# Block-sparse attention layer: a maximum over two PSUM banks, scores in two banks instead of three

**Trace summary.** The page is one execution under the profiler, slowest core; times in us unless marked ns, Lnnn a source line. Parts: engine busy times, 40 slices in busy tenths (PEclk is TensorE's granted clock), DMA queues, the critical chain, the costliest instruction groups (busy, mean ns, idle before and its releaser), DMA issues. The chain is left out here.

```text
span 3266.3 us, 52620 instructions
## 1 busy us (share of the span) xinstructions
PE 3136.1 (96%) x18656; PEld 2174.2 (67%) x18656; DVE 2073.7 (63%) x5630; ACT 1352.6 (41%) x3047; POOL 1735.2 (53%) x1059
## 2 busy tenths in 40 slices
PE   7999999799999999999999999999879999999997
PEld 5888888555555555555555555555469999988886
DVE  7677765566666666666666666666435555555554
ACT  3222222156666566656666666666611111111121
POOL 2222222258887787878787878788812222222221
PEclk9999999799999999999999999999989999999998
DMA  5333332413212222222122221231152332222221
GB/s 177 117 125 126 117 110 84 124 30 81 64 34 71 73 57 59 60 68 67 51 57 67 74 64 37 68 80 38 55 186 85 88 84 78 78 78 78 78 78 39
DMA packets 214054, 260.03 MB, mean 80 GB/s; under 512 B 48160, under 2 KB 131616, under 8 KB 213792
## 3 DMA queue, kind: packets, MB, share of 16 engines
q1 hardware_dynamic: 213792, 256.68, 27.2%
HBM read 165.85 MB, written 90.24 MB: 78 GB/s over the span
## 5 line engine op out<-in xcount | busy, mean ns | idle before, releaser
L1019 ACT ACTIVATE probs<-ps_s 128x512 f32<-128x512 f32 (+3 forms) x2368 | 954.9, 500 | 472.3 <-PE ps_s L1131 466.1
L959 POOL TENSOR_TENSOR total<-total,probs 128x2048 f32<-128x2048 f32 (+6 forms) x288 | 809.4, 2811 | 33.1 <-POOL total L959 2.7
L1131 PE MATMUL ps_s<-qp,kp 97*128 97x512 f32 (+3 forms) x2368 | 778.6, 378 | 7.9 <-ACT probs L1019 3.9
L1131 PEld LDWEIGHTS ps_s<-qp,kp 97*128 97x128 f32 x2368 | 423.8, 191 | 383.9 <-ACT probs L1019 176.0
L1065 DVE CUSTOM_DVE_ANT_0 masked<-ps_d,mask_diag 128x512 bf16<-128x512 f32 (+2 forms) x678 | 427.3, 635 | 207.8 <-PE ps_d L1110 203.7
L1110 PE MATMUL ps_d<-kp,qp 96*128 96x512 f32 (+3 forms) x1360 | 514.9, 386 | 29.7 <-DMA ident_sb<-ident_dram 16.6
L1149 PE MATMUL ps_o<-probs,v_a 128*32 128x512 f32 (+6 forms) x4736 | 481.5, 494 | 21.8 <-POOL probs L935 13.1
L1068 DVE TENSOR_REDUCE part_max<-ps_d 128x1 f32<-128x512 f32 (+4 forms) x606 | 344.4, 572 | 112.2 <-PE ps_d L1110 103.5
L1345 POOL TENSOR_TENSOR rstd<-var_eps,minus_half_f 128x1 f32<-128x1 f32 x96 | 52.9, 551 | 549.9 <-DVE var_eps L1417 549.9
L1110 PEld LDWEIGHTS ps_d<-kp,qp 96*128 96x128 f32 x1360 | 260.9, 193 | 110.7 <-DVE part_max L1065 41.7
L329 POOL TENSOR_TENSOR swapped<-swapped,cos_sin 128x512 f32<-128x512 f32 x80 | 128.9, 1611 | 351.4 <-DVE swapped L418 351.4
(11 more groups left out here) (131 smaller groups left out, 5172.5 us busy)
## 6 DMA issues: line engine op xcount, KB each, us to landing
qp<-q_hi SPq DMA_DIRECT2D x128, 256.0 KB, 3.8
xin<-x_dram SPq DMA_DIRECT2D x32, 512.0 KB, 4.0
q_hi<-hi SPq DMA_DIRECT2D x64, 256.0 KB, 2.0
q_lo<-lo SPq DMA_DIRECT2D x64, 256.0 KB, 2.4
qp<-q_lo SPq DMA_DIRECT2D x64, 256.0 KB, 4.5
o_all<-o_sb SPq DMA_DIRECT2D x64, 256.0 KB, 2.2
ctx_t<-o_all SPq DMA_DIRECT2D x32, 512.0 KB, 6.2
inv<-inv_sums SPq DMA_DIRECT2D x128, 128.0 KB, 5.9
```

The lines of the kernel that those rows point to most:

```text
L959: pool.tensor_tensor(into[:, :, start:end], into[:, :, start:end], probs[gs % 4][:, :, start:end], ALU.add).then_inc(added, 1)
L1019: last = act.activation(probs[gs % 4][:, h, start:end], ps_s[tile % 3][:, start:end], ACT.Exp)
L1131: mm = pe.matmul(ps_s[tile % 3][:, start:end], kp[w // UPB % 2][0:3 * HD + 1, key * P:(key + 1) * P], qp[w % 4][0:3 * HD + 1, h, start:end ...
```

**Starting point.**

- median of three runs: 3268.46 us
- profiled execution: its time, its span: 3268.0 us, 3266.3 us
- mean granted clock of TensorE: 0.984
- PE busy over the span: 3136.1 us, 96%
- DVE busy over the span: 2073.7 us, 63%
- ACT busy over the span: 1352.6 us, 41%
- POOL busy over the span: 1735.2 us, 53%
- 1100 to 1500 us (attention): PE, DVE, ACT, POOL busy: 391.95, 271.15, 246.36, 324.13 us

**Computes.**

```
qkv = layernorm(x) @ w_qkv.T + b_qkv        # 8 groups, each 4 query heads, 1 k, 1 v, head size 32
q, k = rope(q), rope(k)
mask: block i (64 rows) sees block j if j <= i and (i-j < 16 or (j+1) % 8 == 0),
      and within a block only earlier or equal positions
scores = q @ k.T / 32, masked;  probs = softmax(scores);  ctx = probs @ v
x = x + layernorm(ctx @ w_dense.T + b_dense)
x = x + layernorm(ffn(layernorm(x)))        # base weights and 8 low-rank experts, top 2
```

**Change tried.** A maximum item was one matmul of up to 512 columns in one bank, for one head and one query tile; it is now all local keys of a query tile (up to 1,024 columns, two matmuls, two banks), reduced by one masked instruction. The edge block and the vertical block of a tile, 64 or 128 columns, are computed for the four heads into one buffer and reduced by one instruction; half of the partitions' edge results are overwritten with a memset where they don't count. The maxima have two buffers of two banks each, the scores two single banks. The mask is kept as bfloat16. The placing of the items goes by an assumed duration of each instead of their number, and the preparation of the feed-forward weights is cut into 48 jobs instead of 32, with smaller staging.

```diff
+def window_of(tile):
     end = (tile + 1) * P
+    start = max(end - LT * P, 0)
+    return start, end
+def chunk_time(unit, tl, h):
+    start, end = window_of(unit * TPG + tl)
+    return 0.3 + 0.00104 * (QPG * BLOCK * edge_blocks(unit) if h is None else end - start)
...
-    CHUNKS = [[(tl, h, c) for h in range(QPG) for tl in range(TPG)
-               for c in range(len(max_segments(u * TPG + tl)))] for u in range(UPB)]
+    CHUNKS = [[(tl, h) for tl in range(TPG) for h in (*range(QPG), *([None] if edge_blocks(u) else []))]
+              for u in range(UPB)]
-    JOBS = 4 * KC
+    JOBS = 6 * KC
...
-        ps_m = [context.ps_d[:, 0:512], context.ps_d[:, 512:1024], ps("ps_m2")[:]]
-        ps_s = [ps(f"ps_s{i}") for i in range(3)]
+        ps_m = [context.ps_d, ctx.enter_context(nc.psum_tensor("ps_m1", [P, 1024], F32))]
+        ps_s = [ps(f"ps_s{i}") for i in range(2)]
...
 def free_ring(eng, i):
-            if i >= 3:
-                what, w, c = items[i - 3]
+            if i >= 2:
+                what, w, c = items[i - 2]
...
 def maxima(w, c):                      # VectorE
+                if h is None:
+                    dve.reduce_max(of_head[:, :, tl, 1:1 + n_edge],
+                                   bank[:, 0:QPG * n_edge * BLOCK].rearrange("p (h s k) -> p h s k", h=QPG, k=BLOCK),
+                                   AX.X).then_inc(reduced, 1)
+                else:
+                    dve.tensor_tensor_reduce(masked[c % 2][:, 0:end - start], bank[:, 0:end - start],
+                                             mask[:, LT * P - (end - start):LT * P], 1.0, NEG, ALU.add, ALU.max,
+                                             part_max[:, h * TPG + tl, 0:1]).then_inc(reduced, 1)
+                    if n_edge:
+                        dve.memset(of_head[P // 2:P, :, 0:tiles, n_edge], NEG).then_inc(edges_off, 1)
...
 def chunk(w, c):                       # TensorE
+                if h is not None:
+                    for first in range(start, end, 512):
+                        last = min(first + 512, end)
+                        mm = pe.matmul(bank[:, first - start:last - start], query(h), k[0:3 * HD, first:last],
+                                       start=True, stop=True)
...
 def scores(gs, h):                     # TensorE
-                if tile >= 3:
-                    pe.wait_ge(exp_done, tile - 2)
+                if tile >= 2:
+                    pe.wait_ge(exp_done, tile - 1)
-                    mm = pe.matmul(ps_s[tile % 3][:, start:end], kp[w // UPB % 2][0:3 * HD + 1, key * P:(key + 1) * P],
+                    mm = pe.matmul(ps_s[tile % 2][:, start:end], kp[w // UPB % 2][0:3 * HD + 1, key * P:(key + 1) * P],
```

More of the change, by code:

```diff
@@ L58 @@
 CREDIT = 16
-def max_segments(tile):
+def window_of(tile):
     end = (tile + 1) * P
[L67 to L75, removed]
+    start = max(end - LT * P, 0)
+    return start, end
 def has_vertical(tile):
@@ L109, in steps_of, with edge_blocks @@
     return steps
-def bank_width(tile, seg):
-    width = max_segments(tile)[seg][1]
-    return width + BLOCK if seg == 0 and has_vertical(tile) else width
+def edge_blocks(unit):
+    tile = unit * TPG
+    return 0 if tile < LT else 1 + has_vertical(tile)
 def project(nc, x, w_qk, b_qk, w_v, b_v, rope, ident, q_hi, q_lo, k_hi, k_lo, v_out):
@@ L604, in place_maxima @@
     began = [0.0, *itertools.accumulate(times)]
-    count = [len(chunks[w % UPB]) for w in range(units)]
-    done = [0, *itertools.accumulate(count)]
+    done = [0, *itertools.accumulate(sum(chunk_time(w % UPB, *c) for c in chunks[w % UPB]) for w in range(units))]
     due = [(0.0, done[1]), (began[2] - 0.01, done[2])]
@@ L618, in place_maxima @@
     at = lambda c: next(a[0] + (b[0] - a[0]) * (c - a[1]) / (b[1] - a[1])
-                        for a, b in zip(hull, hull[1:]) if c <= b[1])
+                        for a, b in zip(hull, hull[1:]) if c <= b[1] + 1e-6)
     prelude, slots, k = [], [[] for _ in times], 0
     for w in range(units):
-        for c in range(count[w]):
-            if done[w] + c + 1 <= hull[0][1]:
+        total = done[w]
+        for c, chunk in enumerate(chunks[w % UPB]):
+            total += chunk_time(w % UPB, *chunk)
+            if total <= hull[0][1] + 1e-6:
                 prelude.append(("chunk", w, c))
             else:
-                time = at(done[w] + c + 1)
+                time = at(total)
                 while k + 1 < len(times) and began[k + 1] <= time:
@@ L630, in place_maxima @@
                 slots[k].append(("chunk", w, c))
-        if done[w + 1] <= hull[0][1]:
+        if total <= hull[0][1] + 1e-6:
             prelude.append(("row", w, 0))
@@ L718, in attend @@
         sum_sb = sb("sum_sb", [P, TG])
-        HALF_WA = WA // 2
-        staged = sb("staged", [P, HALF_WA])
-        wa_sb = [sb(f"wa_sb_{k}", [P, HALF_WA], F32R) for k in ("hi", "lo")]
+        PART_WA = WA // 4
+        staged = sb("staged", [P, 512])
+        wa_sb = [sb(f"wa_sb_{k}", [P, PART_WA], F32R) for k in ("hi", "lo")]
         idn = context.ident
-        mask_diag, mask_edge = sb("mask_diag", [P, 512]), sb("mask_edge", [P, 2 * BLOCK])
-        masked = [sb(f"masked{i}", [P, 512], BF16) for i in range(2)]
-        ps_m = [context.ps_d[:, 0:512], context.ps_d[:, 512:1024], ps("ps_m2")[:]]
-        ps_s = [ps(f"ps_s{i}") for i in range(3)]
+        mask = sb("mask", [P, LT * P], BF16)
+        masked = [sb(f"masked{i}", [P, LT * P], BF16) for i in range(2)]
+        ps_m = [context.ps_d, ctx.enter_context(nc.psum_tensor("ps_m1", [P, 1024], F32))]
+        ps_s = [ps(f"ps_s{i}") for i in range(2)]
         ps_o, ps_sum = ps("ps_o"), ps("ps_sum")
@@ L731, in attend @@
         ones_set = sem("ones_set")
+        mask_set = sem("mask_set")
         q_in = [sem(f"q_in{i}") for i in range(4)]
@@ L737, in attend @@
         reduced = sem("reduced")
+        edges_off = sem("edges_off")
         neg_done = sem("neg_done")
@@ L771, in job_parts, with job_of @@
         def job_parts(j):
-            n, kind = j // 4, j % 4
+            n, kind = j // 6, j % 6
             if kind < 2:
                 cols = slice(kind * 512, (kind + 1) * 512)
-                return (w_dense[n * P:(n + 1) * P, cols], staged[:, 0:512],
+                return (w_dense[n * P:(n + 1) * P, cols], staged[:],
                         wd[0][:, n, cols], wd[1][:, n, cols], None)
-            cols = slice((kind - 2) * HALF_WA, (kind - 1) * HALF_WA)
-            return (w_all[n * P:(n + 1) * P, cols], staged[:], wa_sb[0][:], wa_sb[1][:],
+            cols = slice((kind - 2) * PART_WA, (kind - 1) * PART_WA)
+            return (w_all[n * P:(n + 1) * P, cols], staged[:, 0:PART_WA], wa_sb[0][:], wa_sb[1][:],
                     [wa[k][n, :, cols] for k in range(2)])
         def kept_before(j):
-            return (j // 4 * 2 + max(j % 4 - 2, 0)) * 32
+            return (j // 6 * 4 + max(j % 6 - 2, 0)) * 32
+        def job_of(w):
+            return w // UPB * 3 + w % UPB - 1 if w % UPB else None
         def job_at(k):
-            w = unit_of[k]
-            return w // 2 if w % 2 == 1 and w // 2 < JOBS and k == phase0[w] + 1 else None
+            return job_of(unit_of[k]) if k == phase0[unit_of[k]] + 1 else None
         @block.sync
@@ L845, in _ @@
             load_q(0)
-            sp.dma_start(mask_diag[:], masks[:, 0:512]).then_inc(consts_in, 16)
-            sp.dma_start(mask_edge[:], masks[:, 512:512 + 2 * BLOCK]).then_inc(consts_in, 16)
+            sp.dma_start(probs[3][:, 0:2, :].rearrange("p h s -> p (h s)"), masks).then_inc(consts_in, 16)
             sp.dma_start(idn[:], ident).then_inc(consts_in, 16)
@@ L890, in _ @@
                     store_sum(w - 1)
[L891 to L894, removed]
+                if i == len(PHASES[w % UPB]) - 1 and job_of(w) is not None:
+                    keep_split(job_of(w))
+                    if job_of(w) + 1 < JOBS:
+                        stage_weights(job_of(w) + 1)
             store_o(UNITS - 1)
@@ L899, in _ @@
             sp.wait_ge(sum_stored, UNITS * 64)
-            sp.wait_ge(wa_stored, 2 * KC * 32)
+            sp.wait_ge(wa_stored, 4 * KC * 32)
         @block.gpsimd
@@ L983, in row @@
                     act.wait_ge(row_in[w % 2], w // 2 * 16)
-                act.activation(max_row[w % 2][:], ps_m[number["row", w, 0] % 3][0:QPG * TPG, 0:P], ACT.Copy
+                act.activation(max_row[w % 2][:], ps_m[number["row", w, 0] % 2][0:QPG * TPG, 0:P], ACT.Copy
                                ).then_inc(row_done, 1)
@@ L1018, in exponents @@
                 for key, start, mid, end in pieces:
-                    last = act.activation(probs[gs % 4][:, h, start:end], ps_s[tile % 3][:, start:end], ACT.Exp)
+                    last = act.activation(probs[gs % 4][:, h, start:end], ps_s[tile % 2][:, start:end], ACT.Exp)
                 last.then_inc(exp_done, 1)
@@ L1046, in _ @@
         def _(dve):
-            dve.wait_ge(consts_in, 48)
+            dve.wait_ge(consts_in, 32)
```

(55 more changed lines are left out.)

**Forecast.** TensorE was taken to set the attention stage's pace, with two score banks making it wait for exponentials. Terms of 145, 20 and 35 us, less under 10 us, gave about +190 us: 3455 us forecast, range 3350 to 3530.

**Outcome.** Run time went up by 6.2%.

The kernel after takes 3473.49 us (median of 4 runs, 3470.59 to 3477.38), the kernel before in the same comparison 3269.16 us: a ratio of 1.0625, 95% interval [1.0607, 1.0644], or 204 us more. The profiled execution has a span of 3470.3 us.

The account below looks back on a forecast made before the run.

Parts of the forecast that it names:

- TensorE's work does not change: Attention stage: TensorE issues the same matmuls over the same columns, two to an item instead of one.
- the removed waits are small: Attention stage: TensorE's waits for maxima are 2.2 us in the cited rows; fewer VectorE waits give back under 10 us.
- The loss in one slot: Attention scores: with two banks, tile h+2 waits for tile h's exponential; usually 0.45 to 0.5 us lost per slot.
- The spacing of 0.52 us: Full attention slot: the four exponentials are spaced 0.52 us, so the first ends at 1.20 us, the second at 1.71.
- 0.6 us for a slot with two maximum items: Full attention slot: third score waits from 0.92 to about 1.25 us, fourth from 1.48 to about 1.76; 0.6 us lost.
- 0.45 to 0.5: Attention slots: usual loss in us per slot, with 1,152 maximum items on 496 slots, 2.3 each.
- The order as a part of it: Attention slot with two maximum items: order score, score, item, score, score, item makes third and fourth scores wait, losing 0.6 us.
- The sum: Whole kernel: score waits, copies and maximum buffers, less fewer VectorE waits, add about 190 us.
- 145 us for full slots: Attention stage: about 300 full slots, each usually losing 0.45 to 0.5 us to score waits, cost 145 us.
- 20 us for slots whose tiles are in two pieces: Attention stage: 96 such slots issue scores more slowly and lose an estimated 0.2 us each, 20 us.
- The 35 us set aside for ScalarE's copies and the two maximum buffers: Attention stage: ScalarE copies between exponentials, and VectorE holding one of two maximum buffers, may add 35 us.

**Why the prediction was right.**

**Main cause.** The change takes a PSUM bank from the score tiles, three to two, and TensorE, which sets the pace of the attention stage, then waits for exponentials. The whole change cost 204 us (3269 to 3473 us). The kernel after has no bank to spare, so a third score bank was won by leaving out the softmax sums; leaving them out with two score banks took 3471.6 us, within 2 us of the kernel after, and with the third bank 3294.7 us, 177 us less. With one score bank taken from the kernel before, and nothing else changed, the time rose from 3269.3 to 3379.8 us.

**TensorE's work does not change, and the removed waits are small: right.** Both profiles have 18,656 matmuls. VectorE needs 1.22 us for 1,024 columns where 1.2 was estimated, and got 71 us less busy without any gain.

**The loss in one slot: right for the full slots.** The prediction laid the score starts out from three rows: exponential 0.59 us after its score, 0.52 us apart, 607 ns long, and so the third score at about 1.25 us instead of 0.92, and the fourth at about 1.76. In the 303 full slots of the kernel after that can be told apart, the median is 1.27 us for the third and 1.76 us for the fourth; with two score banks in the kernel before it is 1.27 and 1.83 us. The spacing of 0.52 us was misread, as a row of four lasting 2.06 us divided by four; as one of the four lasts 0.61 us, they start 0.48 us apart. It changed little, since the first exponential began 0.62 us after its score in the kernel after (1508.44 to 1509.06 us). The forecast of 0.6 us for a slot with two maximum items was somewhat high: with the third bank the fourth score starts at 1.27 us in the median of those slots and without it at 1.76, 0.49 us later, since with three banks too it has to wait for the first exponential. At full clock the full slots lost 0.42 us each against before, where 0.45 to 0.5 was forecast. The Trainium skill, "TensorE: Matmul & The Clock Gate", in "Wait — 56ns, not 53.3ns?", gives 215.7 ns between matmuls of 512 columns at full clock; the rows here show 0.23 us between a score and the maximum matmul behind it.

**The order as a part of it: right.** Two matmuls after every second score leave two scores next to each other. Issuing the two halves apart brought back 82 us (3473.5 to 3391.9 us), 66 us of them by the groups at full clock (118.3 to 114.2 us, 16 times).

**The sum: 190 us against 204.** Its terms for the score waits, 145 us for full slots and 20 us for slots whose tiles are in two pieces, are 165 us. The third bank brought back 177 us with some half clock in it; at full clock a group of four units took 118.3 to 118.7 us without it and 108.2 us with it, or 162 to 169 us over 16 groups. So the total of these terms was right, but not its parts. Added up from the timelines at full clock, from the first score of a slot to that of the next, the kernel after lost against before 128 us in full slots, 33 us in slots of two pieces and 19 us in the 96 slots whose tiles are one piece of 128 to 384 columns. For these last the sum had no term; yet two banks make them wait too:

```profile
1268.17 0.50 PE L1150 MATMUL ps_s<-qp,kp 97*128 97x128 f32 x2 [0.52 <-ACT probs L1024]
```

The 35 us set aside for ScalarE's copies and the two maximum buffers were not measured as such; with the third bank back, 25 us remained above before (3294.7 against 3269.3 us). There TensorE could still wait for an exponential before the fourth score, which reuses the first one's bank, and a maximum matmul waited for VectorE, for instance:

```profile
1507.16 0.30 PEld L1119 LDWEIGHTS ps_d<-kp,qp 96*128 96x128 f32 x2 [0.37 <-DVE part_max L1075]
```

How those 25 us divide between the order of the scores, the maximum buffers, a start of the stage 4.5 us later (634.9 against 630.4 us) and the clock was not tried.

**What the sum left out.** Besides the short slots, TensorE's clock. After the change, ten pieces at 1.2 GHz lie in the attention stage, 78.5 us together, where before had none from 700 to 2360 us. Stretches of equal work took 39.70 and 39.51 us with one such piece and 37.22 us without, so the pieces cost an estimated 26 to 29 us; what the stage grew beyond its loss at full clock is 21 us. At full clock a group of four units took 118.3 us against 107.1, or 179 us over the 16 groups, so the named terms, 190 us, were together 11 us too large, and the clock, which the sum doesn't have, made up for more than that. That 190 lies so near to 204 is in part luck, two misses of opposite sign; either alone would have left the time in the range. The sum also named no waits for GpSimd: TensorE's waits for GpSimd's masking fell from 21.7 to 2.0 us over the run, probably since TensorE now arrives later, which no run tested.

**What to carry to other kernels.**

Count a PSUM bank by the round trip it has to hide: from the start of the matmul through its reader to the release, here 1.27 us for a tile of 512 columns. With n banks, no more than n tiles can start in that time. Where the engine in front is the bottleneck and issues in order, lay out the starts of one slot from the timeline before giving a bank away, for it shows the loss per slot; do it for every kind of slot. Fewer and larger instructions on VectorE, which was 63% busy, were worth nothing here. If banks must be few, put other work singly between the tiles that share them; here that took back 82 us.

**What the runs showed of the hardware that was not expected.**

TensorE's clock fell for moments, though the engine was never idle for long. In the kernel after, the longest wait for an exponential on PE's row was 0.8 us, yet the granted clock fell to 1.2 GHz ten times in the stage, 6.8 or 10.2 us each. One began at about 1150.5 us. The rows of TensorE's waits just ahead of it and at its start, from the timeline:

```profile
1147.69 0.50 PE L1150 MATMUL ps_s<-qp,kp 97*128 97x128 f32 x2 [0.52 <-ACT probs L1024]
...
1150.38 1.28 PE L1150 MATMUL ps_s<-qp,kp 97*128 97x512 f32 x2 [0.54 <-ACT probs L1024]
```

The two waits lie 2.7 us apart, in slots whose scores have no maximum item between the second and the third, and the two matmuls of the second row already take 1.28 us where 0.99 us were usual (at 1509.71 us). The waits alone don't decide it. At the same place of the next group stand the same two waits, 2.7 us apart, and the clock stayed full, with the two matmuls at 0.99 us:

```profile
1268.17 0.50 PE L1150 MATMUL ps_s<-qp,kp 97*128 97x128 f32 x2 [0.52 <-ACT probs L1024]
...
1270.86 0.99 PE L1150 MATMUL ps_s<-qp,kp 97*128 97x512 f32 x2 [0.54 <-ACT probs L1024]
```

With the third score bank two such pieces were left between 700 and 2380 us, 13.7 us together. The Trainium skill describes this in "TensorE: Matmul & The Clock Gate", "A second HAM failure mode: psum-queue depth-cycling": a kernel that cycles through PSUM banks leaves TensorE idle for moments so often that its clock swings between the two levels. The runs here agree in part: 78.5 us at the lower level with two score banks and 13.7 us with three. But two score banks in the kernel before, where single matmuls lie between the scores, left no such piece between 700 and 2470 us, though TensorE waited for exponentials more often there (303 times on PE's row, against 152), so the lost bank alone does not bring it about. Nor do single matmuls between the scores keep it away: the kernel after with the halves of its maxima issued apart had five pieces, 34.1 us, with two score banks. What decides between these cases stays open.
